# Convolution stage of a two-layer block: order of the chunk work, lag of the row work, and the engine that scales the rows

### What does this kernel compute?

```python
channels = weight.shape[0]
xq = ste_sign(x, alpha_x)          # sign of x
wq = ste_sign(weight, alpha_w)
out = dwconv(xq, weight, channels) + dwconv(x, wq, channels)
...
x = x + _L1_conv_ref(_ln_c(x), ...)            # _ln_c: mean and variance over the channels
t = _to_tokens(x)
t = t + _L1_ffn_ref(_ln_t(t), ...)             # per token: gates, softmax over tokens, top 8 of each expert
```

### What was edited?

VectorE makes the remainder of chunk u + 2 at the start of a step, not at its end, and adds chunk u - 2 in place of u - 1. All lags of the row work grow by one step; the inverse roots on GpSimd come one step after the statistics; the search for the best comes one step later and the sum of exponentials two. ScalarE scales all eight columns of a pair, and GpSimd's four and their semaphore are gone. On ScalarE the store of a pair is issued after the split of a chunk.

```diff
--- before.py
+++ after.py
@@ -1635,7 +1635,7 @@
     return [pair for pair in range(PAIRS) if pair_step(pair) + lag == u]
 
 
-TURN_LAG, OUT_LAG, LOAD_LAG, FILL_LAG, ROOT_LAG, SCALE_LAG = 3, 4, 3, 5, 6, 2
+TURN_LAG, OUT_LAG, LOAD_LAG, FILL_LAG, ROOT_LAG, SCALE_LAG = 4, 5, 4, 6, 7, 3
 ROUNDS = 3
 ROOT_STEPS = 4 + 3 * ROUNDS
 
@@ -1685,7 +1685,6 @@
         dev3 = Flow(sem("cv_dev3"), 4 * BATCHES)
         pow3 = Flow(sem("cv_pow3"), BATCHES)
         scaled_a = Flow(sem("cv_scaled_a"), PAIRS)
-        scaled_p = Flow(sem("cv_scaled_p"), PAIRS)
         turned = Flow(sem("cv_turned"), PAIRS)
         turned_out = Flow(sem("cv_turned_out"), PAIRS)
         scored = Flow(sem("cv_scored"), PAIRS)
@@ -1771,7 +1770,6 @@
 
                     def turn(pair):
                         until(pe, scaled_a, i - 1, pair + 1)
-                        until(pe, scaled_p, i - 1, pair + 1)
                         until(pe, turned_out, i - 1, pair)
                         for y in range(8):
                             last = nc.tensor.transpose(ps[:, 4 + y // 4, 128 * (y % 4):128 * (y % 4) + 128],
@@ -1826,7 +1824,7 @@
                     def scale(pair):
                         until(act, pow3, i - 1, pair // 2 + 1)
                         until(act, turned, i - 1, pair + 1 - 2)
-                        for y in range(4):
+                        for y in range(8):
                             at = 8 * (pair % 2) + y
                             last = nc.scalar.activation(xr[:, pair % 2, y, :], X[:, 1 - par, 8 * pair + y, 2:R1], ACT.Copy,
                                                         scale=rs3[:, (pair // 2) % 2, at:at + 1])
@@ -1857,20 +1855,18 @@
                     def load(pair):
                         if drain_live:
                             until(act, scaled_a, i - 1, pair + 1)
-                            until(act, scaled_p, i - 1, pair + 1)
                             act.wait_ge(stored[pair], i * 16)
                         act.dma_start(X[:, 1 - par, 8 * pair:8 * pair + 8, :],
                                       source[bass.ds(i + 1, 1), pair, :, :, :].rearrange("b x y d -> (b x) y d")) \
                             .then_inc(x_in[pair], 16)
 
                     for u in range(CHUNKS):
-                        if drain_live:
-                            for pair in pairs_at(u, 0):
-                                store(pair)
                         now = ahead(i, par, u, 2, conv_live, load_live)
                         if now is not None:
                             split(now)
                         if drain_live:
+                            for pair in pairs_at(u, 0):
+                                store(pair)
                             for pair in pairs_at(u, OUT_LAG):
                                 turn_out(pair)
                             for pair in pairs_at(u, FILL_LAG):
@@ -1880,8 +1876,8 @@
                         if load_live:
                             for pair in pairs_at(u, LOAD_LAG):
                                 load(pair)
-                        if drain_live and u in (12, 17, 22, 27):
-                            sum_up((u - 12) // 5)
+                        if drain_live and u in (14, 19, 24, 29):
+                            sum_up((u - 14) // 5)
 
                 blocks(act, body)
                 for n in range(PAIRS):
@@ -1975,32 +1971,32 @@
                             v.tensor_copy(k.best_at[:, at_b, :].rearrange("p a n -> p (a n)"), idx[:, q, :])
 
                     for u in range(CHUNKS):
-                        if u == 0 and drain_live:
-                            add(i - 1, 1 - par, CHUNKS - 1)
-                        elif u and conv_live:
-                            add(i, par, u - 1)
+                        now = ahead(i, par, u, 2, conv_live, load_live)
+                        if now is not None:
+                            remainder(now)
+                        if u < 2 and drain_live:
+                            add(i - 1, 1 - par, CHUNKS - 2 + u)
+                        elif u >= 2 and conv_live:
+                            add(i, par, u - 2)
                         if drain_live:
                             for pair in pairs_at(u, 0):
                                 statistics3(pair)
                                 if pair % 2:
                                     deviation3(pair // 2)
-                        now = ahead(i, par, u, 2, conv_live, load_live)
-                        if now is not None:
-                            remainder(now)
                         if load_live:
                             for pair in pairs_at(u, ROOT_LAG):
                                 if pair % 8 == 7:
                                     roots2(pair // 8)
-                        if drain_live and u in (10, 15, 20, 25):
-                            best_of((u - 10) // 5)
                         if drain_live and u in (11, 16, 21, 26):
-                            best_at((u - 11) // 5)
+                            best_of((u - 11) // 5)
+                        if drain_live and u in (12, 17, 22, 27):
+                            best_at((u - 12) // 5)
 
                 blocks(dve, body)
 
             @block.gpsimd
             def _(pool):
-                for f in (made, pow3, scaled_p):
+                for f in (made, pow3):
                     f.prime(pool)
                 gp = nc.gpsimd
 
@@ -2017,18 +2013,9 @@
                         until(pool, made, b, 2 * u + 1)
                         gp.tensor_tensor(norm[:, u % 2, :, :], norm[:, u % 2, :, :], by_row[1], ALU.mult).then_inc(made.sem, 1)
 
-                    def scale(pair):
-                        until(pool, pow3, i - 1, pair // 2 + 1)
-                        until(pool, turned, i - 1, pair + 1 - 2)
-                        at = 8 * (pair % 2) + 4
-                        by = rs3[:, (pair // 2) % 2, at:at + 4].rearrange("p (y a) -> p y a", a=1).broadcast_to([128, 4, C])
-                        gp.tensor_tensor(xr[:, pair % 2, 4:8, :], X[:, 1 - par, 8 * pair + 4:8 * pair + 8, 2:R1], by, ALU.mult) \
-                            .then_inc(scaled_p.sem, 1)
-
                     def root3(batch):
                         until(pool, dev3, i - 1, 4 * batch + 4)
                         until(pool, scaled_a, i - 1, 2 * (batch - 1))
-                        until(pool, scaled_p, i - 1, 2 * (batch - 1))
                         gp.tensor_tensor(rs3[:, batch % 2, :], v3[:, batch % 2, :], power[:, 0:16], ALU.pow).then_inc(pow3.sem, 1)
 
                     for u in range(CHUNKS):
@@ -2036,9 +2023,7 @@
                         if now is not None:
                             normalise(now)
                         if drain_live:
-                            for pair in pairs_at(u, SCALE_LAG):
-                                scale(pair)
-                            for pair in pairs_at(u, 0):
+                            for pair in pairs_at(u, 1):
                                 if pair % 2:
                                     root3(pair // 2)
```

### Where does the old version spend its time?

The page is one execution under the profiler, slowest core; times in us unless marked ns, Lnnn a source line. Parts: engine busy times, 40 slices in busy tenths (PEclk is TensorE's granted clock), DMA queues, the critical chain, the costliest instruction groups (busy, mean ns, idle before and its releaser), DMA issues. The chain is left out here.

```text
span 8964.7 us, 230809 instructions
## 1 busy us (share of the span) xinstructions
PE 7569.2 (84%) x64191; PEld 6818.6 (76%) x64191; DVE 7046.0 (79%) x20415; ACT 5181.2 (58%) x14658; POOL 6238.2 (70%) x9104
## 2 busy tenths in 40 slices
PE   7999999989999999999939688888888888748777
PEld 6888888888888888888827577777777777547444
DVE  7999999989999999999943588888888888734222
ACT  4666666678888888898811145545555554501222
POOL 5777777768887887888841578878778878623443
PEclk9999999999999999999959899999999999969665
DMA  2222222214333333333315456656656655334999
GB/s 85 75 70 75 74 71 75 72 64 112 106 104 103 106 106 103 106 106 105 100 49 151 128 150 173 160 146 168 163 144 163 171 147 149 102 93 120 404 399 380
DMA packets 1036610, 1204.84 MB, mean 134 GB/s; under 512 B 127056, under 2 KB 850640, under 8 KB 1002832
## 3 DMA queue, kind: packets, MB, share of 16 engines
q1 hardware_dynamic: 678864, 771.03, 30.1%
q10 hardware_dynamic: 307840, 274.24, 10.6%
q0 software_dynamic: 49152, 151.18, 4.4%
HBM read 777.92 MB, written 417.11 MB: 133 GB/s over the span
## 5 line engine op out<-in xcount | busy, mean ns | idle before, releaser
L1767 PE MATMUL ps_conv<-cv_parts,cv_band 128*128 128x127 f16 (+1 forms) x12288 | 1640.1, 233 | 233.4 <-DMA cv_band<-bands 98.5
L1767 PEld LDWEIGHTS ps_conv<-cv_parts,cv_band 128*128 128x128 bf16 x12288 | 1344.8, 149 | 398.4 <-issue 228.6
L1767 PE MATMUL ps_conv<-cv_signs,cv_band 128*128 128x127 f16 (+1 forms) x12288 | 1631.6, 232 | 0.0
L1767 PEld LDWEIGHTS ps_conv<-cv_signs,cv_band 128*128 128x128 f16 x12288 | 1321.2, 149 | 0.0
L2016 POOL TENSOR_TENSOR cv_norm<-cv_x,cv_mean 128x512 f32<-128x512 f32 x512 | 806.1, 1574 | 421.5 <-DVE cv_parts L1955 357.4
L1901 DVE SCALAR_TENSOR_TENSOR cv_x<-ps_conv,unscale,cv_x 128x128 f32<-128x128 f32 x2048 | 797.9, 458 | 346.2 <-PE ps_conv L1767 330.0
L855 PE MATMUL ps_queries<-ctx,qa_qt 128*128 (+1 forms) x4096 | 820.8, 345 | 179.2 <-ACT qa_qt L910 88.8
L855 PEld LDWEIGHTS ps_queries<-ctx,qa_qt 128*128 128x128 f32 x4096 | 669.5, 193 | 289.9 <-issue 150.6
L896 ACT ACTIVATE qa_qp<-qa_qb,qa_bias,qa_sc 128x128 f32<-128x128 f32 x2048 | 843.9, 494 | 1.3 <-POOL qa_bias L990 1.3
L310 ACT ACTIVATE ka_kp<-ka_kb,ka_bias,ka_sc 128x128 f32<-128x128 f32 x2048 | 841.5, 485 | 0.0
L249 PE MATMUL ps_keys<-wk,ka_x 128*128 128x192 f32 x4096 | 840.7, 328 | 0.0
(11 more groups left out here) (306 smaller groups left out, 20392.1 us busy)
## 6 DMA issues: line engine op xcount, KB each, us to landing
cv_band<-bands SPq DMA_DIRECT2D x4096, 38.2 KB, 2.0
x_wide<-qa_x SPq DMA_DIRECT2D x512, 260.0 KB, 3.9
cv_x<-x_wide ACTq DMA_DIRECT2D x256, 520.0 KB, 4.3
ka_x<-in_x SPq DMA_DIRECT2D x128, 1024.0 KB, 4.8
qa_x<-in_x SPq DMA_DIRECT2D x128, 1024.0 KB, 7.0
x_rows<-cv_x ACTq DMA_DIRECT2D x256, 512.0 KB, 4.2
tc_x<-x_rows SPq DMA_DIRECT2D x512, 256.0 KB, 9.0
out<-tc_o POOLq DMA_DIRECT2D x512, 256.0 KB, 6.2
```

The source lines that it names most:

```text
L1767: last = nc.tensor.matmul(out[:, to], weights.bitcast(BF16) if kind == 0 else weights, moving, start=dy == 1 and step == 0, stop=dy == 2 a ...
```

### How long did it take before?

| what | value |
|---|---|
| median time of 3 runs | 8968.91 us |
| profiled execution, its own time | 8966.36 us |
| its span in the profile | 8964.7 us |
| mean granted TensorE clock | 0.924 of full speed |
| busy: TensorE, VectorE, ScalarE, GpSimd | 84%, 79%, 58%, 70% |

### What did the forecast say?

The prediction took TensorE's busy 952 of 1,100 us as the convolution stage's floor: at best 370 us of 2,760 gained, half taken, about 180 us off, giving 8,790 us, between 8,690 and 8,925 in 8 cases of 10.

### Did it help?

New time over old: 0.987, so faster.

The changed kernel takes 8853.52 us (median of 4 runs, 8848.85 to 8854.92); the kernel before takes 8968.95 us beside it. The ratio is 0.987, with a 95% interval of 0.9854 to 0.9885: 115 us faster, on the forecast side and inside the range, with about two thirds of the 180 us that the forecast took for the likeliest.

What follows compares the result with a forecast made beforehand.

Steps and rivals of the forecast that it cites:

- the forecast side: Whole kernel: faster by over 0.2%, chance 0.82; within 0.2%, 0.06; slower, 0.12.
- the 180 us that the forecast took for the likeliest: Convolution stage: about 180 us off, half of the at best 370 us that TensorE's idle time allows.
- Where the time lies: Convolution stage: TensorE busy 952 of 1,100 us, VectorE 923; neither saturated, they stop each other; TensorE idles 148 us.
- Sums two back take away VectorE's wait for TensorE: VectorE in the convolution: its 122.7 us wait per 1,100 us goes, as the chunk two back has long ended.
- The later row work lets the roots and the maxima be ready when ScalarE comes: ScalarE's in-order waits per 1,100 us: 109.2 us for roots, 93.0 us for maxima; later exponentials cover waits up to 8.3 us.
- ScalarE has room for four more rows, GpSimd's path gets shorter: Row scaling: ScalarE, busy 580 of 1,100 us, takes at most 131.3 us more; GpSimd loses 114.3 us, shortening the normalised chunks' path.
- The forecast's way to the other side: ScalarE's steps with a pair: later splits hold up remainders and TensorE; a third of 327 us exposed, nothing gained: about 9,080 us.
- I take half: TensorE's idle 148 of 1,100 us in the convolution: at best 370 us of 2,760; half taken, about 180 us.
- the bands as keeping their place: Convolution: band loads and copies of transposed rows keep their places, a reason given for taking only half of the possible gain.
- which the forecast had as fixed: TensorE's busy 952 us per 1,100 us in the convolution, taken as the floor.

### Why was the prediction right in direction and too large in size?

The measured outcome, 115 us less (ratio 0.987, 0.9854 to 0.9885), comes from the convolution's steady stage: 0.276 us for each of its 512 chunks of four channels, of which 0.194 is TensorE's idle time and 0.082 its busy time (the granted clock was 0.95 in the stretch before and 0.97 after). The main cause is that the changed parts together take apart a circle of in-order waits between the four engines, and TensorE's idle time at the hand-over of rows, before the transposes and the gate matmuls, fell with it from 0.435 to 0.130 us a chunk. The circle: TensorE ends a chunk, VectorE adds it and only then makes the remainder, the remainder frees GpSimd's buffer, GpSimd normalises, ScalarE splits and only then copies the transposed rows for which TensorE waits. The later lags of the row work alone gave nothing (0.9997). With the lags, scaling on ScalarE gave 0.85% more and sums two back 0.67% more; two of the three parts (scaling, sums two back, remainder first) gave all, 1.4 to 1.5%; the third added nothing. Scaling gave as much without the lags (0.81%). That the parts add up and saturate is shown by those runs; that the circle runs by exactly these steps is read from the kernel's order and the waits.

- **Where the time lies: right.** The forecast held that no engine was saturated and that TensorE and VectorE stopped each other. TensorE's idle time in 2,000 us fell from 276.9 to 215.7 us while 20 chunks more passed, and its busy time a chunk only from 4.645 to 4.563 us.
- **Sums two back take away VectorE's wait for TensorE: the wait went, the reason was too narrow.** It fell from 218.4 us in 2,000 to nothing. But with the sums put one back again in the changed kernel it stayed at 26.6 us, and the kernel took 8828.87 us, no longer than with them two back. And the new order without the later lags, whose wait for TensorE was gone too, took 9109.09 us: 1.7% slower than the kernel before. Scaling on ScalarE alone gained 0.8% while this wait grew to 270.1 us. The wait was a sign of the circle, not its price. VectorE took it up again at another place, 381.5 us for ScalarE's splits (60.7 before); with GpSimd scaling half of the rows again it was 227.9 us, and the stage was as long.
- **The later row work lets the roots and the maxima be ready when ScalarE comes: right, and worthless alone.** ScalarE's waits for roots fell from 196.4 to 21.9 us in 2,000 and those for maxima from 172.7 to none. With the later lags alone the waits for maxima were gone too and those for roots down to 106.4 us, but ScalarE then stood 647.5 us for normalised chunks, where it had stood 404.1. What the lags do is to allow VectorE's new order: without them it costs 1.7%, with them it gains 1.5% (0.9853, with GpSimd still scaling half of the rows).
- **ScalarE has room for four more rows, GpSimd's path gets shorter: right alone, worth nothing in the whole.** Scaling on ScalarE alone gained 0.8% (8892.03 us), and ScalarE's wait for normalised chunks fell from 404.1 to 279.1 us in 2,000. The forecast's way to the other side, that a third of ScalarE's extra work is exposed and the kernel takes 9,080 us, did not come in the stage: VectorE does wait longer for splits, but with GpSimd's four rows put back into the changed kernel the stage was as long (2556.9 and 2560.1 us).
- **The step that failed: "I take half", of TensorE's 148 us in 1,100.** The idle time a chunk fell by 26%, from 0.746 to 0.552 us, not by half: about 99 us over 512 chunks (an estimate from the steady stretch) in place of 180. The row hand-over gave back 0.31 us a chunk (161.4 us of 371.0 chunks to 50.8 us of 391.0), idle time before the convolution's matmuls without a shown cause 0.11 and waits for remainders 0.03, but two other waits grew: for the bands from 0.143 to 0.275 us a chunk and for the sums from nothing to 0.118. The forecast had named the bands as keeping their place; that the wait for them would double it had not priced. A quicker pace alone does not explain it, for with VectorE's new order alone, the slowest kernel, it was 0.339 us a chunk; its cause stays open. The busy time fell by 0.082 us a chunk, about 42 us in all, which the forecast had as fixed.
- **A term that was missing: the drain of the last image.** With nothing beside it, it took 170.7 us, 149.2 before. The later lags made it 8.8 us longer by themselves and the scaling on ScalarE 13.9 us by itself; the 21.5 us are a sixth of what the stage gained (140.0 us). It is luck that the two terms that the forecast did not have, about 42 us of busy time gained and 21.5 us of drain lost, partly cancel and leave the time nearer to the forecast than the idle time by itself, about 99 us, would have.

What stays open is what holds the kernels with the lags and two or three of the parts (scaling, sums two back, remainder first) at 0.52 to 0.57 us of idle time a chunk. The bands are the largest wait of TensorE in the changed kernel (107.6 us of 215.7), but no run changed their buffers or their transfers.

### What carries over to other kernels?

When several in-order engines feed one another in a circle, a large wait on the page is where the circle shows, not what it costs: take a part out of the whole change and also try it alone, since here VectorE's new order alone lost 1.7% and the later lags alone gained nothing, while together they gained 1.5%. Price a loosened circle by the next wait in line (here the bands, 107.6 us of the 215.7 that were left) and not by a share of the idle time, and add what every longer lag and moved row costs where nothing overlaps, in the last pass. Once the circle is open, stop: the scaling on ScalarE, as the third part to open it, added nothing but 10 us of drain.

### What did the runs show of the hardware?

VectorE's small operations ahead of the roots, 128x16, were held up by GpSimd. With GpSimd scaling four rows of each pair, in the changed order, the first of the four had a median of 673 ns, and the next two had medians of 178 and 176 ns and a longest of 1.08 and 1.32 us; with GpSimd's rows gone the first had a median of 189 ns and the same two took 190 ns at most (tile view, min/median/max in ns). With GpSimd's rows:

```profile
L1916 DVE TENSOR_TENSOR cv_w<-cv_bn x99: 185/673/833, 5254.7 to 7248.6; 128x16 f32<-128x16 f32 x99
L1917 DVE SCALAR_TENSOR_TENSOR cv_w<-cv_bn x99: 171/178/1083, 5255.4 to 7249.4; 128x16 f32<-128x16 f32 x99
L1920 DVE SCALAR_TENSOR_TENSOR cv_w<-cv_w x99: 159/176/1321, 5255.5 to 7249.5; 128x16 f32<-128x16 f32 x99
```

Without them; the first of the four still met GpSimd at times:

```profile
L1913 DVE TENSOR_TENSOR cv_w<-cv_bn x99: 184/189/1070, 5253.8 to 7244.5; 128x16 f32<-128x16 f32 x99
L1914 DVE SCALAR_TENSOR_TENSOR cv_w<-cv_bn x99: 171/179/190, 5253.9 to 7244.6; 128x16 f32<-128x16 f32 x99
L1917 DVE SCALAR_TENSOR_TENSOR cv_w<-cv_w x99: 174/175/179, 5254.0 to 7244.7; 128x16 f32<-128x16 f32 x99
```

The longest met GpSimd's multiply of a chunk, which started 0.01 us ahead of it; both ended within 0.03 us of each other (timeline, start and length in us, with GpSimd's rows):

```profile
5543.51 1.30 POOL L2017 TENSOR_TENSOR cv_norm<-cv_norm,cv_rs 128x512 f32<-128x512 f32 x1
...
5543.52 1.32 DVE L1920 SCALAR_TENSOR_TENSOR cv_w<-cv_w 128x16 f32<-128x16 f32 x1
```

In the same way one that started at 5255.46 us, 0.11 us behind a scaling of GpSimd that took 1.09 us, took 1.00 us.

The remainders, which like these read two operands in SBUF, had a mean of 884 ns with GpSimd's rows and 786 ns without, at a median of 693 ns in both; the sums, which read one tile in PSUM and one in SBUF, took 461 and 462 ns. Together VectorE was busy 4.47 us a chunk with GpSimd's rows and 4.04 us without, and the stage was as long: its own time no longer set the pace. The Trainium skill says in "SBUF — State Buffer", section "SBUF: two separate sides", that a VectorE instruction with two SBUF inputs and a GpSimd instruction that reads SBUF share a pair of ports, that whichever starts first has it for its whole length, and that the other is fully blocked. The trace agrees: the longest of these small operations, 1.32 us, started just behind a GpSimd instruction of 1.30 us and ended with it.
